# Patch pooling as two half-width products side by side, with the channel mean moved into the embedding weights

### What is the reference?

```python
def _ln_c(v, eps=1e-06):
    m = jnp.mean(v, axis=1, keepdims=True)
    s = jnp.var(v, axis=1, keepdims=True)
    return (v - m) / jnp.sqrt(s + eps)

# x is (16, 512, 24, 12), pe_W is (512, 192)
p = x.reshape(B, C, 3, H // 3, 3, W // 3).mean(axis=(3, 5))
tok = p.reshape(B, C, 9).transpose(0, 2, 1) @ pe_W + pe_b
...
x = x + _L0_conv_ref(_ln_c(x), L0_conv_pe_W, ...)
t = t + _L0_ffn_ref(_ln_t(t), ...)
x = x + _L1_conv_ref(_ln_c(x), L1_conv_pe_W, ...)
t = t + _L1_ffn_ref(_ln_t(t), ...)
```

### What was edited?

Each tile's pooling product becomes two, of 64 columns of weights and 256 channels each; one writes partitions 0 to 63 of PSUM, the other partitions 64 to 127. The first nine tiles of a half (four images, 36 patch rows) and the last nine go to different columns of the PSUM bank. The products of three tiles are issued together. The channel mean is no longer taken off the patch rows: their 128 partitions are copied as they are, transposed, and put in order by two ScalarE copies. Instead, once a layer, TensorE sums the embedding weights over the channels by a product with ones, and VectorE takes 1/512 of that sum off each weight. The router's load and the last stores count on other semaphores.

```diff
-RW = 2 * TT - 6
+PW = P // 2
+RW = PW + TT // 2 - 6
...
-        ptok = sb("ptok", [TT, CH], f32, patch)
+        ptok = sb("ptok", [P, CH], f32, patch)
...
# TensorE, patch
-                    if t >= LAG:
-                        i = t - LAG
-                        if i % PG == 0:
-                            pe.wait_ge(ri_ready, c * NPG + i // PG + 1)
-                        cut = TT - 6 - 3 * (P * i // ROWT)
-                        pe.matmul(PS[0:TT, pb, :], ri[:, i // PG % RRING, i % PG, cut:cut + TT], xt[:, i % XR, :],
-                                  start=i == 0, stop=i == TL - 1).then_inc(pooled, 1)
+                    if t >= LAG and (t - LAG) % PG == 0:
+                        pe.wait_ge(ri_ready, c * NPG + (t - LAG) // PG + 1)
+                        for i in range(t - LAG, t - LAG + PG):
+                            run, q = i // TG, i % TG
+                            cut = RW - PW - 3 * (P * q // ROWT)
+                            for half in range(2):
+                                last = pe.matmul(PS[half * PW:(half + 1) * PW, pb, run * RC:(run + 1) * RC],
+                                                 ri[:, i // PG % RRING, i % PG, cut:cut + PW],
+                                                 xt[:, i % XR, half * RC:(half + 1) * RC],
+                                                 start=q == 0, stop=q == TG - 1)
+                            last.then_inc(pooled, 1)
+                yield at + int(25 * rate)
+                if h == 0:
+                    pe.wait_ge(lw, layer_loads(l))
+                    pe.wait_ge(xtok_ready, (c + 1) * TL)
+                    for k in range(KC):
+                        last = pe.matmul(PS[:, tb + 1, 0:HID], ones, peW[:, k, :], start=k == 0, stop=k == KC - 1)
+                    last.then_inc(pe_summed, 1)
                 yield at + int(27 * rate)
                 pe.wait_ge(ptok_ready, c + 1)
                 for k in range(KC):
-                    last = pe.transpose(PS[:, qb, k * TT:(k + 1) * TT], pk[:, k * P:(k + 1) * P], ident[0:TT, 0:TT])
+                    last = pe.transpose(PS[:, qb, k * P:(k + 1) * P], pk[:, k * P:(k + 1) * P], ident)
                 last.then_inc(ptok_T, 1)
# TensorE, mixer
-                pe.wait_ge(lw, (l + 1) * 6 * 16)
+                pe.wait_ge(lw, layer_loads(l))
+                pe.wait_ge(pe_centred, l + 1)
# ScalarE, patch
-                act.activation(pT[:, h, :, :], PS[:, qb, 0:KC * TT].rearrange("p (k t) -> p k t", k=KC), ACT.Copy)\
-                    .then_inc(p_ready, 1)
+                for run in range(2):
+                    last = act.activation(
+                        pT[:, h, :, run * QT:(run + 1) * QT].rearrange("p (half k) t -> p half k t", half=2),
+                        PS[:, qb, run * RC:(run + 1) * RC]
+                        .rearrange("p (k half t) -> p half k t", k=2, half=2)[:, :, :, 0:QT], ACT.Copy)
+                last.then_inc(p_ready, 1)
# VectorE, patch
-                    v.tensor_tensor(ri[:, g % RRING, :, TT - 6:TT],
+                    v.tensor_tensor(ri[:, g % RRING, :, RW - PW:RW - PW + 6],
...
                 v.wait_ge(pooled, (c + 1) * TL)
-                link(v.bn_stats(stp[:, :], PS[0:TT, pb, :]))
-                link(v.bn_aggr(mvp[:, :], stp[:, :]))
-                v.tensor_scalar(pk[:, :], PS[0:TT, pb, :], mvp[:, 0:1], None, ALU.subtract).then_inc(ptok_ready, 1)
+                v.tensor_copy(pk[:, :], PS[:, pb, :]).then_inc(ptok_ready, 1)
+                if h == 0:
+                    v.wait_ge(pe_summed, l + 1)
+                    v.scalar_tensor_tensor(peW[:, :, :], PS[:, tb + 1:tb + 2, 0:HID].broadcast_to((P, KC, HID)), -1.0 / CH,
+                                           peW[:, :, :], ALU.mult, ALU.add).then_inc(pe_centred, 1)
```

More of the change, by code:

```diff
@@ L196, in metaformer @@
         RI_b = sb("RI_b", [P, RRING, PG, RW], f32, first)
-        ptok_b = sb("ptok_b", [TT, CH], f32, first)
+        ptok_b = sb("ptok_b", [P, CH], f32, first)
         first.close()
@@ L250, in metaformer @@
         pT = sb("pT", [P, 2, KC, TT])
-        mvp, stp = sb("mvp", [TT, 2]), sb("stp", [TT, 6])
         gated = ExitStack()
@@ L319, in metaformer @@
         ptok_ready, ptok_T, p_ready, tok_ready = sem("ptok_ready"), sem("ptok_T"), sem("p_ready"), sem("tok_ready")
+        pe_summed, pe_centred = sem("pe_W_summed"), sem("pe_W_centred")
         veh_ready, rsh_ready, tk_ready, tkT, tT_ready = (
@@ L344, in metaformer @@
             sem("sg_ready"), sem("mul_done"), sem("it_hi"), sem("it_ready"), sem("dn_added"))
-        rw_loaded, rout_loaded, wb_ready, wb_sb, rw_ready = (
-            sem("rw_loaded"), sem("rout_loaded"), sem("wb_ready"), sem("wb_sb"), sem("rw_ready"))
+        rout_loaded, wb_ready, wb_sb, rw_ready = (
+            sem("rout_loaded"), sem("wb_ready"), sem("wb_sb"), sem("rw_ready"))
         lt_free, logits_ready, nmr_ready, xnorm = sem("lt_free"), sem("logits_ready"), sem("nmr_ready"), sem("xnorm")
@@ L366, in metaformer @@
         f_ready, f_added, stored, stored_last = sem("f_ready"), sem("f_added"), sem("stored"), sem("stored_last")
-        stored_end = sem("stored_end")
         def tile_of(h, t):
@@ L388, in xn_tile, with layer_loads @@
             return xn_buffer(t // LG)[:, t % LG, :]
+        def layer_loads(l):
+            return 16 * (6 * (l + 1) + l)
         def xn_stores(b, h):
@@ L506, in second_layer @@
                 load_layer(1)
-                sp.dma_start(rw, router).then_inc(rw_loaded, 16)
+                sp.dma_start(rw, router).then_inc(lw, 16)
             def load_gate_up(e):
@@ L593, in _ @@
                     sp.dma_start(out[IB + b].rearrange("(k p) s -> p k s", p=P)[:, :, s0 - b * S:s1 - b * S],
-                                 X[:, :, HALF + s0:HALF + s1]).then_inc(stored_end, 16)
-            sp.wait_ge(stored, 16 * IB)
+                                 X[:, :, HALF + s0:HALF + s1]).then_inc(stored, 16)
+            sp.wait_ge(stored, 16 * (IB + 3))
             sp.wait_ge(stored_last, 16 * (IB - 2))
-            sp.wait_ge(stored_end, 16 * 3)
             for r in range(2):
@@ L799, in mixer @@
                     yield step(13)
-                    pe.wait_ge(rw_loaded, 16)
                     for k in range(KC):
@@ L1125, in mixer @@
                 yield step(12)
-                act.wait_ge(lw, (l + 1) * 6 * 16)
+                act.wait_ge(lw, layer_loads(l))
                 act.activation(negA[:, :, :], alog[:, :, :], ACT.Exp).then_inc(ea_ready, 1)
@@ L1492, in mixer @@
                     v.wait_ge(wb_sb, 1)
-                    v.wait_ge(rw_loaded, 16)
+                    v.wait_ge(lw, layer_loads(1))
                     link(v.tensor_copy(eyeR[:, :, 0:P], ident.unsqueeze(1).broadcast_to((P, KC, P))))
```

### What did one profiled run look like?

How to read it: one execution, slowest core, us unless ns; L and a number is a source line. 1 busy time by engine, 2 the same in 40 slices (tenths; PEclk the granted TensorE clock), 3 DMA queues, 4 the chain that set the end, 5 groups by cost and what they waited for, 6 DMA issues and landing times. The chain is left out here.

```text
span 1183.2 us, 18118 instructions
## 1 busy us (share of the span) xinstructions
PE 1037.4 (88%) x5916; PEld 869.4 (73%) x5916; DVE 741.8 (63%) x1449; ACT 477.4 (40%) x987; POOL 281.6 (24%) x264
## 2 busy tenths in 40 slices
PE   6877789778899997789988999889979999999985
PEld 3555688768797797689986677667857888888863
DVE  5776759998867567867785433675558334444327
ACT  3362227422343235226503334632752344443333
POOL 1104502100100003002102332631432444433421
PEclk9976799889999999899989999999988999999996
DMA  8426738677698366445744447453671689996568
GB/s 278 160 68 251 249 109 299 210 239 237 223 342 309 113 214 217 169 173 204 249 188 170 178 161 264 177 196 100 241 273 56 223 323 337 352 339 207 188 248 311
DMA packets 94662, 261.60 MB, mean 221 GB/s; under 512 B 10040, under 2 KB 48408, under 8 KB 78704
## 3 DMA queue, kind: packets, MB, share of 16 engines
q1 hardware_dynamic: 59800, 173.78, 41.0%
q0 software_dynamic: 14624, 48.64, 11.6%
q10 hardware_dynamic: 20152, 38.02, 10.2%
HBM read 168.59 MB, written 91.82 MB: 220 GB/s over the span
## 5 line engine op out<-in xcount | busy, mean ns | idle before, releaser
L719 PE MATMUL ps<-sb_xnH,sb_ring 128*128 128x288 f32 x512 | 163.0, 318 | 17.3 <-DVE sb_sg L1802 7.6
L1012 PE MATMUL ps<-sb_w,sb_xtH 128*128 x344 | 153.4, 446 | 12.9 <-DVE sb_hh L1862 10.9
L720 PE MATMUL ps<-sb_xnH,sb_ring 128*128 128x288 f32 x512 | 154.8, 302 | 0.0
L721 PE MATMUL ps<-sb_xnL,sb_ring 128*128 128x288 f32 x512 | 154.3, 301 | 0.0
L1855 DVE TENSOR_TENSOR sb_xtL<-ps,sb_xtH 128x512 fp32r<-128x512 f32 x86 | 59.4, 691 | 143.9 <-ACT sb_xtH L1291 143.8
L682 POOL DMA_INDIRECT y_dram<-sb_ysb,sb_target x86 | 87.2, 1014 | 241.9 <-ACT sb_ysb L1311 225.1
L1014 PE MATMUL ps<-sb_w,sb_xtH 128*128 x344 | 138.9, 404 | 0.0
L1013 PE MATMUL ps<-sb_w,sb_xtL 128*128 x344 | 138.7, 403 | 0.0
L719 PEld LDWEIGHTS ps<-sb_xnH,sb_ring 128*128 128x128 f32 x512 | 99.8, 195 | 22.6 <-DVE sb_sg L1802 8.6
L673 POOL DMA_INDIRECT sb_xs<-xn_dram,sb_source x86 | 89.2, 1037 | 69.4 <-DVE sb_source L1758 43.8
L720 PEld LDWEIGHTS ps<-sb_xnH,sb_ring 128*128 128x128 f32 x512 | 100.1, 195 | 2.7 <-issue 2.6
(11 more groups left out here) (247 smaller groups left out, 2283.7 us busy)
## 6 DMA issues: line engine op xcount, KB each, us to landing
w_dram<-sb_ring SPq DMA_DIRECT2D x48, 1024.0 KB, 5.0
sb_w<-w_dram SPq DMA_DIRECT2D x48, 1024.0 KB, 7.1
sb_ring<-w_dram SPq DMA_DIRECT2D x24, 1024.0 KB, 6.6
sb_raw<-in_w_ffn SPq DMA_DIRECT2D x24, 512.0 KB, 5.9
sb_raw<-in_w_ffn SPq DMA_DIRECT2D x48, 256.0 KB, 5.5
sb_X<-in_x SPq DMA_DIRECT2D x16, 576.0 KB, 8.7
sb_g<-y_dram ACTq DMA_DIRECT2D x18, 512.0 KB, 8.8
xn_dram<-sb_XN ACTq DMA_DIRECT2D x14, 512.0 KB, 5.0
```

Of the source, the lines that this page charges most:

```text
L719: pe.matmul(out_ap, w[0], xh, start=start, stop=False)
L720: pe.matmul(out_ap, w[1], xh, start=False, stop=False)
L721: return pe.matmul(out_ap, w[0], xl, start=False, stop=stop)
L1012: pe.matmul(PS[:, 1, :], xtH[:, i % 2, k, :], wh, start=k == 0, stop=False)
```

### What were the times without the change?

| what | value |
|---|---|
| median of 3 runs | 1189.14 us (1186.34 to 1190.71) |
| span of the profiled execution | 1183.2 us |
| TensorE products busy | 1037.4 us, 88% of the span |
| VectorE busy | 741.8 us, 63% |
| ScalarE busy | 477.4 us, 40% |
| pooling products (line 747) busy | 71.9 us, 144 instructions |

### What was expected?

TensorE was taken to set the pace for half of where the change acts. Products saving 20 to 30 us, less 8 of drains and 3 of additions, two thirds on the path, gave about 11 us: 1178 us, between 1167 and 1190.

### Did it help?

Faster: a run takes 1.6% less time than it did.

| | before | after |
|---|---|---|
| median of 4 runs each, on the same chips | 1187.74 us (1183.70 to 1190.71) | 1165.78 us (1162.48 to 1169.10) |
| ratio | 1 | 0.9839, 95% interval 0.9810 to 0.9868 |
| span of the profiled execution | 1183.2 us | 1166.6 us |
| pooling products busy | 71.9 us, 144 instructions | 37.1 us, 288 instructions |
| TensorE products busy | 1037.4 us | 1021.6 us |

The change makes the kernel faster by 1.6%: 0.0161 x 1187.74 = 19 us by the ratio, 16 to 23 us by its interval; the medians of the table lie 22 us apart, inside that. The two profiled executions lie 16.6 us apart; that of after took 1168.49 us, near the upper end of its range, so a difference read from this one pair is a little short.

The account below looks back on a forecast made before the run.

Parts of the forecast that it names:

- The ideal of 30.7 us: Pooling products on TensorE: halves of 256 columns side by side save 7.7 us a patch, 30.7 us in all.
- The loads: Pooling weights on TensorE: four loads a tile at 0.14 us, 0.57 us if serial, then 5 us less a patch.
- The drains: Entering and leaving the side-by-side arrangement may drain TensorE's array twice in each of 24 groups, up to 8 us.
- The sum: TensorE products save 20 to 30 us, less 8 and 3 us of costs; two thirds on the path, about 11 us.
- added column sums and wider transposes: TensorE additions: two sums of eight 192-column instructions, 1.3 us each, and four transposes a patch, 0.2 us; 3 us.
- The share that reaches the end: Two thirds overall: nearly whole in slices 13, 14, 23, 24; perhaps half in slices 1 to 3.
- The shorter end of a patch: At a patch's end, part of the 2.2 us wait for the channel mean is removed; no separate size given.
- halves that do not overlap: Pooling keeps its time, with array drains and column sums on top: about 1195 us; chance of slower 0.08.

### Why was the prediction right in its direction and short in its size?

The forecast was 1178 us, between 1167 and 1190, faster by 11 us, because pooling products cut into two halves of 256 channels would run side by side in TensorE's array, and two thirds of the time saved there would reach the end. The median was 1165.78 us, 1.2 us below the range; by the ratio on shared chips, 0.9839 x 1189.14 = 1170 us, it is inside it. The gain was 19 us by the ratio.

**Main cause: the two halves run at the same time in TensorE's array.** The pooling products of three tiles, a group, took 2.58 us before and take 1.45 us after. With all of the change kept, but both halves put into the same columns of the array, a group took 2.73 us and the kernel 1190.38 us, 1.0067 of the kernel before instead of 0.9839.

**The ideal of 30.7 us was right.** The forecast took the overlap, before any cost, to be worth that much of TensorE's time. With the overlap taken away the pooling grew by 24 groups x 1.28 = 30.7 us.

**The loads were priced too high, the first step that missed.** The forecast allowed for four loads a tile one after the other, 0.57 us, and so put the saving at 20 to 30 us. Twelve loads of 0.132 to 0.137 us are 1.6 us and fit into a group of 1.45 us: loads overlap one another and the products, and whatever they add lies within the 0.27 us a group that is counted next. The Trainium skill, TensorEngine Tiling (Array Packing), Key Properties, says that different tiles can load weights and multiply in parallel; the trace agrees, with these 1.45 us.

**The drains were about right.** The forecast took up to 8 us for going into and out of the side-by-side arrangement in 24 groups. Measured: 0.10 us on the way in and 0.17 us on the way out, 24 x 0.27 = 6.5 us at most, as some groups start after a wait. With one tile at a time, so with 60 separate stretches of such products instead of 23, the kernel took 0.9904 of the kernel before. The same section of the Trainium skill says that changing the tiling mode drains the engine; the trace agrees, with these 0.27 us a group.

**The sum.** 30.7 us of overlap, less 6.5 of drains and 3 of added column sums and wider transposes, is 21 us of TensorE; the forecast had 9 to 19 us there. Two thirds of 9 to 19 us are 6 to 13 us, so its 11 us already lay above the middle of its own sum.

**The share that reaches the end was put too low, and this is the other step that missed.** Two thirds were assumed. Of the 30.7 us of TensorE that both halves in the same columns gave back, 23 us (profiled spans) to 27 us (ratios, give or take 5) were seen at the end, 0.76 to 0.88. Stage by stage the forecast had expected half to come through ahead of the feed-forward products and nearly all of it in the second layer, and that held in the main: ahead of the feed-forward, with TensorE at 6 to 8 tenths, two patches saved 12 us of products less 1.4 us of sum, and the first feed-forward product started 5.5 us earlier, half. What was lost there is seen in the timeline: from one group to the next 3.44 us (16.29 to 19.73) instead of 3.87, with 0.34 us of waiting for ScalarE's copies, and 1.82 us ahead of the last group for VectorE's weights. Beside the experts, where TensorE was at 9 tenths, the patch saved 6 us of products and moved the next stage by 6.8 us. Beside the dense feed-forward, also at 9 tenths, it saved 6 us less 1.4 us of sum, and 3.2 us came through, two thirds; there the last group waited 1.89 us for VectorE, and then the clock fell:

```profile
391.65 2.14 PE L751 MATMUL ps<-sb_xtok,sb_RI 128*64 128x256 f32 x12 [1.89 <-DVE sb_RI L1426]
393.71 0.61 PE L722 MATMUL ps<-sb_xnH,sb_ring 128*128 128x288 f32 x1
```

From 391.6 to 395.6 us the granted clock averaged 0.60, so it was mostly at the lower of its two levels, 1.2 GHz; that group lasted 2.06 us and not 1.45. Before the change the clock was 1.00 all through this patch. Whether the wait caused the fall stays open: with one tile at a time a like wait of 1.73 us in this patch left the clock at 1.00.

**The shorter end of a patch** was named as a part of the 2.2 us that TensorE waited there for the channel mean, but stands in no term of the forecast's sum. The mean moved into the weights alone gave 0.9973 of the kernel before, some 3 us (1 to 6): real, but a sixth of the gain. In the kernel after the change the wait in the first layer's second patch stayed, 2.32 us after 2.22, since the copy stands behind other work on VectorE; with the mean moved alone it fell to 1.21 us. Three full-width products at once, with the mean moved, gave 1.0007.

The way in which it could have ended slower, halves that do not overlap at about 1195 us, so 6 us above the kernel before, was right as a mechanism: with both halves in the same columns it took 1190.38 us, 1.0067 of the kernel before, which is 8 us.

### What carries over to other kernels?

If a product's weights fit into 64 columns and its moving side (the operand that streams through the array) can be cut in two, write the halves to different partition halves of PSUM: twelve such instructions took 1.45 us here, and 2.73 us when all of them went to the same half. Put several such products together: each change in and out cost about a quarter of a microsecond, and 60 stretches of them instead of 23 gave some 8 of 27 us back. Read the share that will reach the end from each stage's busy slices, and price each stage by itself: half came through where the engine was at 6 to 8 tenths, all of it where it was at 9 and no pooling group waited for another engine, two thirds where it was at 9 but the last group waited for VectorE.

### What did the runs show of the hardware?

Loads of 64 columns did not set the pace although their durations add up to more than the group lasts (1.6 us in 1.45 us). The time lost on the way in and out belongs to the 64-column form and not to the overlap: with both halves in the same columns, a group still took 2.73 us for 2.56 us of columns, and the four transposes ahead of it 0.53 us (653.04 to 653.57) where they took 0.43 us ahead of a product with 72 columns of weights. It does not grow with the group: the way out took 0.15 us after four instructions and 0.17 us after twelve.
